# Scaling of the odd attention heads: all on GpSimd, with a second factor of 1

## The edit

In `normalise_odd` on GpSimd each of the two instructions multiplies by `rdenom` and then by the constant 1.0, where before it had the one multiplication. GpSimd runs it in all batches; VectorE's own `normalise_odd` and its call in batch 0 are gone.

```diff
@@ gpsimd: normalise_odd
                 for qt, (c, w) in enumerate(((1, P), (C0 + 1, N))):
                     i = g.tensor_scalar(score[:, s, c:c + w], score[:, s, c:c + w],
-                                        rdenom[:, s, qt:qt + 1], None, ALU.mult)
+                                        rdenom[:, s, qt:qt + 1], 1.0, ALU.mult, ALU.mult)
                 i.then_inc(odd_done, 1)
@@ gpsimd: batch
-                    if attends(b) and not (isinstance(b, int) and b == 0):
+                    if attends(b):
                         normalise_odd(b, p)
@@ vector
-            def normalise_odd(b, p):
-
-                s = (2 * p + 1) % RING
-                dve.wait_ge(rdenom_done, PAIRS * b + p + 1)
-                for qt, (c, w) in enumerate(((1, P), (C0 + 1, N))):
-                    i = v.tensor_scalar(score[:, s, c:c + w], score[:, s, c:c + w],
-                                        rdenom[:, s, qt:qt + 1], None, ALU.mult)
-                i.then_inc(odd_done, 1)
@@ vector: batch
                         denominators(b, p)
-                        if isinstance(b, int) and b == 0:
-                            normalise_odd(b, p)
```

## The computation

```python
sim = jnp.einsum('bhid,bjd->bhij', q, k) + bias      # one row of scores per query, 257 columns
sim = jnp.where(causal_mask, neg, sim)
sim = jnp.where(mask_p[:, None, None, :], sim, neg)
attn = jax.nn.softmax(sim, axis=-1)                  # exp, then divided by the row's sum
out = jnp.einsum('bhij,bjd->bhid', attn, v)
...
```

## The kernel as it stood

| | |
|---|---|
| median of 3 runs | 431.73 us (429.44 to 432.42) |
| the profiled execution: its time, its span | 433.66 us, 431.9 us |
| granted TensorE clock, mean | 0.964 |
| TensorE busy | 392.9 us (91%), 3500 matmuls |
| GpSimd busy | 333.4 us (77%), 401 instructions |
| VectorE busy | 305.2 us (71%), 1052 instructions |
| ScalarE busy | 287.2 us (66%), 873 instructions |

### Profiler output for the unedited kernel

The page is one execution under the profiler, slowest core; times in us unless marked ns, Lnnn a source line. Parts: engine busy times, 40 slices in busy tenths (PEclk is TensorE's granted clock), DMA queues, the critical chain, the costliest instruction groups (busy, mean ns, idle before and its releaser), DMA issues.

```text
span 431.9 us, 11215 instructions
## 1 busy us (share of the span) xinstructions
PE 392.9 (91%) x3500; PEld 351.0 (81%) x3500; DVE 305.2 (71%) x1052; ACT 287.2 (66%) x873; POOL 333.4 (77%) x401
## 2 busy tenths in 40 slices
PE   5686987979999999999899999999999999798995
PEld 5675876959789987989799987998798979677985
DVE  2578996666876788577876788487866786556554
ACT  3385797667784878477875878478856795467122
POOL 4269737688996899769987899779976999578243
PEclk9578998989999999999999999999999999969999
DMA  6482331000000100010100110010000010000000
GB/s 209 172 307 99 105 117 29 25 2 2 27 3 11 41 27 0 0 49 0 27 0 12 36 27 0 0 49 27 0 0 24 0 27 2 26 0 26 2 25 26
DMA packets 13036, 16.86 MB, mean 39 GB/s; under 512 B 2384, under 2 KB 11344, under 8 KB 12880
## 3 DMA queue, kind: packets, MB, share of 16 engines
q1 hardware_dynamic: 12432, 15.78, 11.2%
q10 hardware_dynamic: 576, 0.73, 0.5%
HBM read 14.41 MB, written 2.10 MB: 38 GB/s over the span
## 4 chain that ended last, share of the span: by engine, by line
PE 58%; POOL 16%; DVE 12%; issue 9%; ACT 2%; DMA 2%; DVEq 0%; POOLq 0%; SPq 0%; ACTq 0%
PE G_ps L1120 12%; PE G_ps L1122 10%; PE G_ps L1121 10%; PE O_ps L1251 8%; PE S_ps L1217 8%; PE T_ps L1232 7%; POOL score L528 5%; POOL score L489 4%; POOL y_l L519 3%; DVE score L943 2%; DMA scratch<-in_wq 2%; DVE pT L967 2%; POOL x_rs L493 1%; DVE o_l L973 1%; DVE x_st L916 1%
## 5 line engine op out<-in xcount | busy, mean ns | idle before, releaser
L657 ACT ACTIVATE score<-score,neg_max 128x129 f32<-128x129 f32 (+1 forms) x256 | 113.4, 446 | 18.1 <-DVE neg_max L943 17.1
L489 POOL TENSOR_TENSOR score<-maskrow,bias 128x386 f32<-128x386 f32 x128 | 120.6, 963 | 3.6 <-PE T_ps L1232 1.9
L528 POOL TENSOR_SCALAR score<-score,rdenom 128x128 f32<-128x128 f32 x112 | 91.6, 828 | 22.1 <-DVE rdenom L951 21.6
L943 DVE CUSTOM_DVE_ANT_0 score<-S_ps,score 128x129 f32<-128x129 f32 (+1 forms) x256 | 76.3, 353 | 39.8 <-PE S_ps L1217 21.0
L666 ACT ACTIVATE score<-score,rdenom 128x128 f32<-128x128 f32 (+1 forms) x128 | 51.1, 448 | 35.1 <-DVE rdenom L951 35.1
L1232 PE MATMUL T_ps<-ident,score 128*128 128x128 f32 x384 | 55.3, 282 | 17.6 <-POOL score L528 13.2
L1232 PEld LDWEIGHTS T_ps<-ident,score 128*128 128x128 f32 x384 | 43.8, 144 | 22.5 <-issue 21.4
L1251 PE MATMUL O_ps<-pT,v_live 128*64 128x256 f32 (+1 forms) x512 | 52.0, 348 | 0.0
L657 ACT ACTIVATION_READ_ACCUMULATOR score<-score,neg_max 128x1 f32 x256 | 48.2, 188 | 0.0
L1217 PE MATMUL S_ps<-k_h,q_h 64*128 64x130 f32 (+1 forms) x256 | 43.4, 335 | 5.2 <-DVE neg_max L943 3.0
L1251 PEld LDWEIGHTS O_ps<-pT,v_live 128*64 128x64 f32 x512 | 33.5, 144 | 16.2 <-issue 6.5
(11 more groups left out here) (113 smaller groups left out, 1147.0 us busy)
## 6 DMA issues: line engine op xcount, KB each, us to landing
xs<-in_x SPq DMA_DIRECT2D x8, 256.0 KB, 3.0
scratch<-in_q SPq DMA_DIRECT2D x4, 512.0 KB, 3.5
scratch<-in_s SPq DMA_DIRECT2D x4, 512.0 KB, 4.8
scratch<-in_x SPq DMA_DIRECT2D x8, 256.0 KB, 2.7
out_rows<-out_sb SPq DMA_DIRECT2D x16, 128.0 KB, 1.7
bias<-in_bias_rows SPq DMA_DIRECT2D x1, 1544.0 KB, 7.5
scratch<-in_wo SPq DMA_DIRECT2D x2, 512.0 KB, 3.6
bias<-in_bias_rows SPq DMA_DIRECT2D x1, 772.0 KB, 10.6
```

Source lines behind the costliest of these rows:

```text
L489: g.tensor_tensor(score[:, h % RING, :], maskrow[:, :], bias[:, h, :], ALU.subtract).then_inc(score_bias, 1)
L528: i = g.tensor_scalar(score[:, s, c:c + w], score[:, s, c:c + w], rdenom[:, s, qt:qt + 1], None, ALU.mult)
L657: a.activation(score[:, s, c:c + w], score[:, s, c:c + w], ACT.Exp, bias=neg_max[:, s, qt:qt + 1], scale=-1.0, accum_out=denom[:, s, qt:qt ...
L943: v.tensor_tensor_reduce(out=score[:, s, c:c + w], in0=S_ps[i][:, s0:s0 + w], in1=score[:, s, c:c + w], scale=1.0, scalar=3.0e38, op0=ALU. ...
```

## Measured

The edit saved 3.6% of the run time.

The changed kernel takes 415.05 us in the median of four runs (412.96 to 418.41), against 431.71 us before: a ratio of 0.964 (95% interval 0.959 to 0.968), 16.7 us less. The profiled execution took 412.96 us, with a span of 411.1 us. It is the fastest of its four, and the profiled execution before (433.66 us) is slower than the median there, so the two traces differ by 20.8 us, more than the medians.

What follows compares the result with a forecast made beforehand. TensorE was taken to set the pace of the steady part, with at most about 15 us to win; 431.7 less 7 us (steady scaling waits) and 3 us (batch 0) gave 421.7 us, predicted as 421.5 us, range 412 to 432.

Steps and rivals of the forecast that it cites:

- That TensorE sets the pace of the steady part and leaves little to win: From 70 to 390 us TensorE is busy for 305.16 of 320 us, so at most about 15 us can be won.
- That a second operation costs nothing, and the form with one may be the slow one: GpSimd's odd-head scaling: a second factor need cost nothing; about 0.9 us a pair instead of 1.66, freeing 42 us of GpSimd.
- That half of the transposes' 13.2 us wait would stay, because ScalarE's even head starts at the same moment, so 7 us for the steady part: TensorE's transposes waiting for GpSimd's scaling: about half of 13.2 us stays because of ScalarE's even head; 7 us gained.
- That moving batch 0 off the busiest engine, VectorE, gains 3 us, and some even if the second factor does nothing (429 us): Batch 0, 20 to 70 us: eight pairs fit GpSimd's 16.6 us free; 3 us gained of 3.7 us waits for VectorE's scaling.
- The way to the slower side: GpSimd's scaling: second operation costs 1.66 us more for each of 56 pairs, end about 475 us; slower by over 1% 0.14.

## Afterwards

### Why the prediction came out, and where its terms missed

The main cause of the 16.7 us: on GpSimd the form of the scaling with a second factor is the shorter one, 1.06 us a pair instead of 1.66, and this cleared a queue on GpSimd that held TensorE's transposes up (14 times, 11.8 us, from 70 to 390 us before; once, 0.6 us, after). The second factor alone, with VectorE still scaling batch 0, took 419.08 us against 430.69, so 11.6 us are shown to be its own. Putting the saved time back on GpSimd with a spare one-factor instruction of 0.6 to 0.8 us a pair brought 430.05 to 434.98 us. As this spare instruction has the one-factor form, it does not part the length of the form from its other effects; that the queue is the way is read from the trace before, where in a steady batch all of TensorE's listed waits (1.6 us) were for the scaling, and the scaling came late behind instructions of GpSimd without a gap over 0.15 us. What made up the rest, the move of batch 0 or the granted clock, is not settled.

*That TensorE sets the pace of the steady part and leaves little to win* was right: TensorE stood idle for 1.56 of 47.40 us a batch before and for 0.06 of 45.70 after. Nearly nothing is left there for GpSimd to give; with a spare two-factor instruction that made a pair 1.35 us long in place of 1.06, a batch grew by only 0.13 us.

*That a second operation costs nothing, and the form with one may be the slow one*, read from the mask's conversion (410 ns for 256 columns with two operations), was right: the 256-column scaling fell from 928 to 484 ns, and with GpSimd scaling all batches by one factor it kept 944 ns. The 0.9 us forecast for a pair was 1.06 us, 1.43 us in batch 0.

*That half of the transposes' 13.2 us wait would stay, because ScalarE's even head starts at the same moment, so 7 us for the steady part*, was the term mis-sized. It took the scaling to start with the reciprocal. But where TensorE waited longest in a steady batch, at its first pair, the scaling began 1.55 us behind the reciprocal, because GpSimd's queue had next to no gap, and the even head was done 1.3 us before TensorE came to wait; from 70 to 390 us no transpose waited for ScalarE's scaling. Batches 2 to 6 gained 234.79 - 227.14 = 7.65 us, and of TensorE's 7.65 us of idle time in them 0.55 us was left. Batch 1 gained 4.1 us and the part from batch 7 on 5.0 us in the profiled executions. With the factor alone these two were 3.0 and 4.3 us. Some of this goes with the clock: TensorE's busy time over batch 1, for the same matmuls, was 41.78 us at a granted mean of 0.93 before, 40.30 at 0.96 with the factor alone and 38.75 at 1.00 after; over most of batch 7 the mean was 0.92 before and 0.96 after. Whether the change itself brought the higher clock is not settled.

*That moving batch 0 off the busiest engine, VectorE, gains 3 us, and some even if the second factor does nothing (429 us)*, was the step that failed. With the move alone, and one factor, the kernel took 435.15 us, 1.2% slower. GpSimd's 16.6 us of idle time from 20 to 70 us was counted as room for the scalings, but much of it did not lie where they were due. In the kernel before 6.73 us of it was one wait, for the high part of a weight:

```profile
61.56 2.39 POOL L536 TENSOR_TENSOR w_l<-scratch,w_h 128x1024 fp32r<-128x1024 f32 x1 [6.73 <-ACT w_h L710]
```

From 25.12 to 47.19 us, where the reciprocals of three pairs came, it idled for less than 1 us. With the scalings moved there GpSimd was busy for 45.01 of 50 us, and transposes waited 7.0 us for it instead of 3.7 us for VectorE. With the short form they waited too, 7.2 us, so the waits for VectorE were exchanged for waits for GpSimd: TensorE idled for 7.5 us of batch 0 before, 7.3 us after the change, and 10.2 us with the move and one factor. With the short form the move does not hurt: both parts together took 415.05 us, and 416.68 us with 0 added in place of multiplying by 1, against 419.08 us for the factor alone. But the intervals of the factor alone and of the changed kernel meet, and at an equal clock of 0.93 batch 0 took 45.15 us with the move (and 0 added) and 45.43 without, so a gain from the move is not shown.

*The way to the slower side*, a second operation that costs as much again as the first (475 us), did not occur in any form tried.

The forecast of 421.5 us was thus 6 us too high: the second factor gave 11.6 us where 7 were counted. The 3 us counted for batch 0 took up part of that difference by luck.

### What to carry to other kernels

Before moving work from GpSimd, look for another instruction of the same kind on it in the trace and compare ns per column: a form that does more can be shorter. Read a wait on an engine together with when that engine started the work: if it started late behind a full queue, all its instructions count, also those that nobody waits for, and nearly the whole wait can go. An engine's idle time in a stretch is not room for work that is due at a set moment.

### What the runs showed of the hardware

The short form, with two factors, took 377 ns for 128 columns and 491 ns for 256 where a spare instruction of the one-factor form ran ahead of it, some 0.9 ns a column over a fixed part of about 260 ns. The one-factor form took 609 ns for 128 columns (as a spare instruction behind the scaling) and 944 ns for 256 (as the scaling, with GpSimd scaling all batches), an estimate of 2.6 ns a column. So it is the time per column that the one-factor form loses, not the start.

A scaling is drawn out where it meets one certain instruction of VectorE, a SCALAR_TENSOR_TENSOR of 512 columns on `scratch`. In batches 2 to 6 of the kernel after, the two scalings of a pair took 0.82 to 0.86 us in the 25 pairs read where none of these ran beside their start, and 1.09 to 1.34 us in the 14 where one did. One such pair began at 232.35 us and took 1.33 us, beside this instruction:

```profile
232.37 0.70 DVE L866 SCALAR_TENSOR_TENSOR scratch<-scratch 128x512 f32<-128x512 f32 x1 [0.23 <-ACT scratch L643]
```

That puts the mean of the first, 128-column instruction (575 ns) above that of the second (484 ns). VectorE's instruction can lose as well: over one steady batch it took 1152 ns in the mean before and 688 ns after. Which of the two is drawn out, and why, no run here shows.

The Trainium skill, page "GPSIMD Engine Reference", section 3.1, puts a short loop body at 1.03 cycles an element, limited by the read and write ports; at the 1.2 GHz of its example that is an estimate of 0.86 ns a column. The two-factor form agrees (0.9 ns here). The same page, section 4.1, says that one-input work runs roughly at line rate; the one-factor form, which has one input tensor too, took 2.6 ns a column here, and the measurement decides. Why it is slower, no run here shows.
